# Adding residual and o projection sums in one PSUM bank ahead of the second layer norm

### Which function is being tuned?

```python
x = x + attention(_layernorm(x), ...)     # x: (4, 256, 512); 32 heads, 8 key heads of 128, rope, causal
#   out of the heads (4096 wide) @ _dequant(o_codes, o_scales) -> 512
x = x + ffn(_layernorm(x), ...)

def _layernorm(x, axis=-1, eps=1e-05):
    m = jnp.mean(x, axis=axis, keepdims=True)
    v = jnp.var(x, axis=axis, keepdims=True)
    return (x - m) / jnp.sqrt(v + eps)

gate = jnp.einsum('bsh,mh->bsm', x, W_gate)   # m = 1792
up = jnp.einsum('bsh,mh->bsm', x, W_up)
h = jax.nn.silu(gate) * up
out = jnp.einsum('bsm,hm->bsh', h, W_down)
```

### What does the change do?

TensorE puts the residual into one bank (`ps_s[1]`) by a product of the identity with it, ahead of the last group's outputs, and adds the blocks of the three sums to the same bank. Statistics and normalisation read this bank; ScalarE copies it to SBUF afterwards for the last residual addition. The square of the inverse deviation and its product with the half variance become one operation per tile. ScalarE casts the first four tiles of the down weights between loading its table and taking the root; GpSimd casts the other ten after the normalised rows are written.

```diff
-        sum_banks = [*ps_s, ps_u[2], ps_u[3]]
+        sum_bank = ps_s[1]
...
-        x2, row2, y_sb = x_res, raw_rows[0], raw_rows[1]
+        x2_copy, row2, y_sb = x_all[:, 1, :], raw_rows[0], raw_rows[1]
...
                 act.activation(table_probe[:, 2:3], eps_sb[:], ACT.Sqrt)
+                for m in range(DOWN_EARLY):
+                    act.wait_ge(d_down, 16 * DOWN_LOADED)
+                    copy(down_32[:, m, :], down_16[:, m, :]).then_inc(down_cast_act, 1)
                 root(TILES, 1)
...
+                act.wait_ge(ln_row, TILES + 2)
+                copy(x2_copy, sum_bank[:]).then_inc(f_rest, 1)
...
-                    dve.tensor_tensor(a, y, y, ALU.mult).then_inc(ln_chain, 1)
-                    dve.wait_ge(ln_chain, done + 3)
-                    dve.tensor_tensor(b, a, half, ALU.mult).then_inc(ln_chain, 1)
-                    dve.wait_ge(ln_chain, done + 4)
+                    for t in range(tiles):
+                        one = slice(t, t + 1)
+                        dve.scalar_tensor_tensor(out=b[:, one], in0=y[:, one], scalar=half[:, one], in1=y[:, one],
+                                                 op0=ALU.mult, op1=ALU.mult).then_inc(ln_chain, 1)
...
-                dve.wait_ge(d_own, 16)
-                for c in range(KT):
-                    dve.wait_ge(o_t, c + 1)
-                    dve.tensor_tensor(x2[:, kcols(c)], x_res[:, kcols(c)], sum_banks[c][:, 0:P], ALU.add).then_inc(f_x2, 1)
-                dve.wait_ge(f_x2, KT)
-                statistics(TILES, [x2])
+                dve.wait_ge(f_x2, 1)
+                statistics(TILES, [sum_bank[:]])
                 inverse_deviation(TILES, 1)
                 for i in range(2):
                     half = slice(i * HALF, (i + 1) * HALF)
-                    normalise(TILES, x2[:, half], row2[:, half])
+                    normalise(TILES, sum_bank[:, half], row2[:, half])
...
+                dve.wait_ge(f_rest, 1)
...
-                    dve.tensor_tensor(y_sb[:, half], x2[:, half], y_banks[i][:, 0:HALF], ALU.add).then_inc(f_y, 1)
+                    dve.tensor_tensor(y_sb[:, half], x2_copy[:, half], y_banks[i][:, 0:HALF], ALU.add).then_inc(f_y, 1)
...
-                pool.wait_ge(d_down, 16 * sum(len(part) for part in DOWN_LOADS))
-                for m in range(MT):
+                pool.wait_ge(d_down, 16 * DOWN_LOADED)
+                pool.wait_ge(ln_row, TILES + 2)
+                for m in range(DOWN_EARLY, MT):
                     cast_down(m)
...
+                pe.wait_ge(t_copy, of_pair(LAST, 1))
+                pe.wait_ge(d_own, 16)
+                pe.matmul(sum_bank[:], ident[:], x_res, start=True, stop=False)
                 for h in range(HPG):
                     output(LAST, h)
 
-                pe.wait_ge(t_copy, of_pair(LAST, 1))
-                outputs_read(LAST - 1, 3)
...
-                        mm = pe.matmul(sum_banks[c][:, 0:P], summed[:, c, :], ident[:], start=n == 0, stop=n == len(sums) - 1)
-                        if n == len(sums) - 1:
-                            mm.then_inc(o_t, 1)
+                        mm = pe.matmul(sum_bank[:, kcols(c)], summed[:, c, :], ident[:], start=False,
+                                       stop=(n, c) == (len(sums) - 1, KT - 1))
+                mm.then_inc(f_x2, 1)
...
                     if c == 0:
-                        pe.wait_ge(down_cast, MT)
+                        pe.wait_ge(f_rest, 1)
+                        pe.wait_ge(down_cast_act, DOWN_EARLY)
+                    if tiles[-1] >= DOWN_EARLY:
+                        pe.wait_ge(down_cast, tiles[-1] + 1 - DOWN_EARLY)
```

More of the change, by code:

```diff
@@ L57 @@
 DOWN_LOADS = [[slice(2 * c, 2 * c + 2) for c in part] for part in (range(4), range(4, 7))]
+DOWN_LOADED = sum(len(part) for part in DOWN_LOADS)
 DOWN_LAG = 1
+DOWN_EARLY = 4
 SCALE = P ** -0.5
@@ L128, in layer_kernel @@
         mv = sb("mv", [P, TILES + 1, 2], F32)
-        ln = sb("ln", [P, 6, TILES + 1], F32)
+        ln = sb("ln", [P, 5, TILES + 1], F32)
         k_codes = ring("k_codes", CODES, [P, KT, P], I32)
@@ L198, in layer_kernel @@
         ln_32, ln_hi, ln_lo = sem("ln_32"), sem("ln_hi"), sem("ln_lo")
-        k_cast, q_cast, wv_prod, o_cast, o_cast_last, o_cast_v, down_cast = (
-            sem(n) for n in ("k_cast", "q_cast", "wv_prod", "o_cast", "o_cast_last", "o_cast_v", "down_cast"))
+        k_cast, q_cast, wv_prod, o_cast, o_cast_last, o_cast_v, down_cast, down_cast_act = (
+            sem(n) for n in ("k_cast", "q_cast", "wv_prod", "o_cast", "o_cast_last", "o_cast_v", "down_cast", "down_cast_act"))
         m_chain, m_ones, m_mm = sem("m_chain"), sem("m_ones"), sem("m_mm")
@@ L210, in layer_kernel @@
         t_mm, t_copy, pv_mm, pv_hi, pv_lo = sem("t_mm"), sem("t_copy"), sem("pv_mm"), sem("pv_hi"), sem("pv_lo")
[L211 to L215, removed]
+        o_mm, o_zero, o_acc, o_scaled, o_sum = (
+            sem(n) for n in ("o_mm", "o_zero", "o_acc", "o_scaled", "o_sum"))
+        f_x2, f_rest, f_gate, f_up, f_silu, f_h, f_hi, f_lo, f_down, f_y_mm, f_y = (
+            sem(n) for n in ("f_x2", "f_rest", "f_gate", "f_up", "f_silu", "f_h", "f_hi", "f_lo", "f_down", "f_y_mm", "f_y"))
         def loaded(g, dmas, slots=CODES):
@@ L564, in inverse_deviation @@
                     own, norm = slice(first, first + tiles), first // TILES
-                    root, half, y, a, b, c = (ln[:, n, own] for n in range(6))
-                    done = 5 * norm
+                    root, half, y, b, c = (ln[:, n, own] for n in range(5))
+                    done = sum(3 + n for n in (TILES, 1)[:norm])
                     dve.wait_ge(ln_mv, first + tiles)
@@ L571, in inverse_deviation @@
                     dve.wait_ge(ln_chain, done + 2)
-                    dve.tensor_tensor(a, y, y, ALU.mult).then_inc(ln_chain, 1)
-                    dve.wait_ge(ln_chain, done + 3)
-                    dve.tensor_tensor(b, a, half, ALU.mult).then_inc(ln_chain, 1)
-                    dve.wait_ge(ln_chain, done + 4)
+                    for t in range(tiles):
+                        one = slice(t, t + 1)
+                        dve.scalar_tensor_tensor(out=b[:, one], in0=y[:, one], scalar=half[:, one], in1=y[:, one],
+                                                 op0=ALU.mult, op1=ALU.mult).then_inc(ln_chain, 1)
+                    dve.wait_ge(ln_chain, done + 2 + tiles)
                     dve.scalar_tensor_tensor(out=c, in0=b, scalar=1.5, in1=y, op0=ALU.add, op1=ALU.mult).then_inc(ln_chain, 1)
-                    dve.wait_ge(ln_chain, done + 5)
+                    dve.wait_ge(ln_chain, done + 3 + tiles)
                 def statistics(first, rows):
@@ L588, in normalise @@
                 def normalise(t, rows, to):
-                    dve.tensor_scalar(to, rows, mv[:, t, 0:1], ln[:, 5, t:t + 1], ALU.subtract, ALU.mult).then_inc(ln_row, 1)
+                    dve.tensor_scalar(to, rows, mv[:, t, 0:1], ln[:, 4, t:t + 1], ALU.subtract, ALU.mult).then_inc(ln_row, 1)
                 def product(out, codes, scale):
```

### Where does the old version spend its time?

One profiled execution on the slowest core, in us unless ns is written; L12 is line 12 of the kernel. 1 busy time (PEld: TensorE's weight loads), 2 busy tenths in 40 slices (PEclk: granted clock), 3 DMA queues, 4 the chain that ended last, 5 costly groups with the idle time before them and its releaser, 6 DMA issues.

```text
span 155.1 us, 3745 instructions; the slowest of 8 cores (148.9 to 155.1 us)
## 1 busy us (share of the span) xinstructions
PE 139.1 (90%) x1312; PEld 115.3 (74%) x1312; DVE 107.6 (69%) x363; ACT 99.6 (64%) x246; POOL 85.2 (55%) x100
## 2 busy tenths in 40 slices
PE   5859999999999899999998899996688967999992
PEld 4544535866788798888987888985477946999981
DVE  0840451987949999999999999986685884232332
ACT  3451526774879799999999799793588641233230
POOL 3015006899533798795996995999235995000000
PEclk9985555996999999999999999999959997799998
DMA  4889999999980069179495600707999600000002
GB/s 139 127 182 346 234 311 312 304 374 318 279 327 18 0 249 370 63 278 370 97 362 190 249 25 0 273 4 256 287 301 366 284 0 4 0 0 4 0 0 70
DMA packets 8818, 28.59 MB, mean 184 GB/s; under 512 B 1112, under 2 KB 2008, under 8 KB 7520
## 3 DMA queue, kind: packets, MB, share of 16 engines
q1 hardware_dynamic: 8800, 28.36, 56.6%
HBM read 28.10 MB, written 0.26 MB: 183 GB/s over the span
## 4 chain that ended last, share of the span: by engine, by line
PE 44%; POOL 19%; DVE 13%; issue 11%; ACT 7%; DMA 2%; DVEq 0%; SPq 0%; POOLq 0%; ACTq 0%
PE ps_u L1165 9%; PE ps_s L1064 6%; PE ps_u L952 4%; POOL roped L842 3%; POOL prob L849 3%; POOL turn L838 3%; DVE prob L697 3%; PE ps_u L1042 3%; PE ps_s L999 3%; PE ps_s L985 3%; PE ps_u L964 3%; PE ps_u L929 3%; POOL roped L830 2%; PE ps_pv L1193 2%; POOL out_t_pool L856 2%
## 5 line engine op out<-in xcount | busy, mean ns | idle before, releaser
L669 DVE SCALAR_TENSOR_TENSOR raw<-ps_u,unit_scale,raw 128x128 f32<-128x128 f32 x96 | 27.0, 341 | 6.8 <-ACT raw L406 5.9
L610 DVE SCALAR_TENSOR_TENSOR out_t<-ps_u,out_scale_m,out_t 128x128 f32<-128x128 f32 x84 | 22.9, 340 | 0.7 <-PE ps_u L1042 0.7
L1042 PE MATMUL ps_u<-heads_hi,wo 128*128 128x128 f16 x124 | 16.5, 222 | 1.9 <-ACT v_sb L362 1.0
L952 PE MATMUL ps_u<-xn_lo,wq 128*128 128x128 f16 x128 | 18.2, 231 | 0.0
L952 PE MATMUL ps_u<-xn_hi,wq 128*128 128x128 f16 x128 | 18.1, 231 | 0.0
L1042 PE MATMUL ps_u<-heads_lo,wo 128*128 128x128 f16 x124 | 16.5, 222 | 0.0
L658 DVE SCALAR_TENSOR_TENSOR raw_k<-ps_u,unit_scale,raw_k 128x256 f32<-128x256 f32 x24 | 11.5, 481 | 6.8 <-ACT raw_k L400 6.2
L952 PEld LDWEIGHTS ps_u<-xn_hi,wq 128*128 128x128 f16 x128 | 13.2, 104 | 3.8 <-issue 3.8
L964 PE MATMUL ps_u<-wv,xn 128*128 128x128 f32 x128 | 15.8, 277 | 0.2 <-issue 0.2
L421 ACT ACTIVATE prob<-prob,least 128x128 f32<-128x128 f32 (+1 forms) x32 | 14.2, 446 | 2.5 <-DVE least L682 1.8
L964 PEld LDWEIGHTS ps_u<-wv,xn 128*128 128x128 f32 x128 | 14.9, 192 | 0.9 <-issue 0.8
(11 more groups left out here) (146 smaller groups left out, 354.1 us busy)
## 6 DMA issues: line engine op xcount, KB each, us to landing
q_codes<-qc SPq DMA_DIRECT2D x16, 512.0 KB, 9.7
o_codes<-oc SPq DMA_DIRECT2D x8, 1024.0 KB, 6.4
k_codes<-kc SPq DMA_DIRECT2D x8, 256.0 KB, 9.1
v_codes<-vc SPq DMA_DIRECT2D x8, 256.0 KB, 9.8
down<-wd SPq DMA_DIRECT2D x7, 256.0 KB, 7.3
q_codes<-wg SPq DMA_DIRECT2D x1, 1792.0 KB, 12.6
up<-wu SPq DMA_DIRECT2D x1, 1792.0 KB, 17.4
x_all<-x SPq DMA_DIRECT2D x2, 256.0 KB, 3.2
```

The source lines that it names most:

```text
L610: dve.scalar_tensor_tensor(out=out_t[:, c, :], in0=out_bank(g, h)[:, kcols(c)], scalar=out_scale_m[:, c, HPG * g + h:HPG * g + h + 1], in1 ...
L669: dve.scalar_tensor_tensor(out=row, in0=halves_of(ps_u[Q_BANK[h]][:, kcols(k)]), scalar=unit_scale[:, g, 1 + h, k:k + 1], in1=row, op0=ALU ...
L952: mm = pe.matmul(halves_of(ps_u[Q_BANK[h]][:, kcols(k)]), wq[g % RING][:, h, k, :], halves_of(part[:, k, :])[:, :, 0:EARLY], start=part is ...
L1042: mm = pe.matmul(halves_of(out_bank(g, h)[:, kcols(c)]), wo[n][:, h, kcols(c)], part[n][:, h // 2, :, h % 2, :], start=part is heads_hi, s ...
```

### How fast was the old version?

| What | Value |
|---|---|
| Median of 2 runs | 157.13 us (156.77 and 157.49) |
| Profiled execution, device time | 156.97 us |
| Its span, slowest core (core 3) | 155.1 us |
| Spans of the 8 cores | 148.9 to 155.1 us |
| Mean granted TensorE clock of the cores | 0.908 (core 3) to 0.954 (core 1) |
| PE, DVE, ACT, POOL busy on core 3 | 139.1, 107.6, 99.6, 85.2 us |
| Last sum by the chain that ended last | 123.4 us |
| First gate product by that chain | 130.06 us |

### What did the forecast say?

The prediction took a serial stretch to bound the kernel: VectorE's chain to the second layer norm, then TensorE's filler products. An earlier gate start and regained clock gave 157.1 - 2.1 - 1.4 = 153.6 us, range 152.0 to 155.5 us.

### Faster or slower?

The kernel now takes 154.27 us (median of 11 executions, 153.09 to 155.72), against 156.89 us before (10 executions). The profiled execution took 152.88 us; its slowest core is core 1 with a span of 150.8 us.

What follows compares the result with a forecast made beforehand.

Steps and rivals of the forecast that it cites:

- The additions of the residual: Ahead of the second layer norm: the residual skips four VectorE additions that end 0.45 us after the last sum, -0.45 us.
- The operations on one column: VectorE's chain: without GpSimd's casts beside them they run faster than 0.55 us each, and one of three goes, -1.4 us.
- The normalisation: Second layer norm: 0.65 us per half becomes 0.4 us from PSUM without GpSimd; -0.3 us first half, -0.5 us both.
- The start of the gate products: After the second layer norm: VectorE ready near 126.2 us, filler products bind, first gate product about 2.1 us earlier.
- The clock: First gate products, 130 to 135 us: granted clock 0.66 costs 1.7 us; most returns on the slowest cores, -1.4 us.
- The added work: Residual product (about 0.9 us) in TensorE pauses, four ScalarE casts (about 0.5 us each) and a ScalarE copy: nearly free.
- The rival for slower: Output tail, root, filler products and clock (1.7 us lost) all go badly: about 159 us; slower by over 2%, chance 0.01.

### Why was the prediction right?

The forecast was 153.6 us, with a range of 152.0 to 155.5 us, for a kernel that took 157.13 us; measured were 154.27 us, against 156.89 us before, a ratio of 0.9805 (0.9738 to 0.9872). The time lies in the range. Whether the gain is over 2% (given a chance of 0.60) or under it (0.39) stays open, as the interval holds both. The main cause is what it named: VectorE's chain ahead of the second layer norm, held up by GpSimd's casts, had made TensorE late, and the pause had cost TensorE its clock. With the timing of the casts alone put into the kernel before, the stretch from the first sum product to the first gate product shrank from 8.9 to 7.1 us on all cores, where the whole change gives 6.96 us, and the kernel took 153.52 us against 156.45 us.

**The additions of the residual (forecast: 0.45 us less).** The statistics begin 3.26 us after the first sum product before (121.15 to 124.41 us) and 2.93 us after (120.38 to 123.31 us). That is 0.33 us. The forecast counted from the last sum to the end of the additions and left out that the statistics wait in turn for the last product.

**The operations on one column (forecast: 1.4 us less).** 1.82 us became 0.45 us: 1.37 us. The reason given, GpSimd's casts beside them, holds. With the casts moved and nothing else, each of the three took 0.16 us. With the casts left beside the shorter chain, the last operation took 0.55 us. The timeline of the kernel before, core 3 (the third of them is L576 at 127.12 us, 0.55 us):

```profile
125.68 0.16 DVE L570 RECIPROCAL ln<-ln 128x1 f32<-128x1 f32 x1 [0.17 <-ACT ln L457]
125.88 0.63 DVE L572 TENSOR_TENSOR ln<-ln 128x1 f32<-128x1 f32 x1
126.54 0.55 DVE L574 TENSOR_TENSOR ln<-ln 128x1 f32<-128x1 f32 x1
...
128.44 0.44 PE L1049 MATMUL ps_s<-ident,raw 128*128 128x128 f32 x2 [1.80 <-DVE raw L589]
```

The ends show how the casts did it: GpSimd's fourteen casts take 8.23 us from 121.82 us on, so one ends every 0.588 us, at 126.52, 127.11 and 127.70 us, and the three operations end at 126.51, 127.09 and 127.67 us. Each ended with a cast, and the same holds on the other cores. A reciprocal and a multiplication with constants on the same column, which have one tensor input, took 0.15 to 0.17 us with or without casts. The Trainium skill, "SBUF — State Buffer", section "Who interferes with whom", says that a VectorE instruction with two SBUF inputs contends with a GpSimd instruction that reads SBUF, and that whoever issues first gets the port pair that both share for its whole instruction. The ends agree with it: 0.58 us apart, where a cast takes 0.588 us.

**The normalisation (forecast: 0.5 us less, 0.3 us for the first half).** It went from 1.30 to 1.00 us for both halves, 0.3 us less, and so by 0.15 us for the first half. This is the step that was wrong in size and in reason: 0.4 us a half was taken from an operation of twice the columns that also reads PSUM, and 0.5 us was measured; and that GpSimd's absence would help it was wrong. From PSUM it takes 1.00 us with the casts beside it and without. From SBUF it takes 1.30 us with them and 0.73 us without; a nearer row for the latter stood in the trace of the kernel before, whose first norm took 0.54 us for 512 columns from SBUF with GpSimd idle. So reading the bank shields the normalisation from GpSimd, but with GpSimd idle it is 0.27 us slower than the SBUF it replaced. The Trainium skill, "VectorE: DVE Perf Modes", section "Why PSUM operands drop a tier", has an f32 operand in PSUM hold an operation to the single rate; 1.00 against 0.73 us points the same way.

**The start of the gate products (forecast: 2.1 us earlier, bound by the filler products).** It is 1.95 us earlier on every core. The forecast's 2.1 us was the sum of what VectorE saves (0.45 + 1.4 + 0.3 us), though it had the filler products bind, and they end where they did before. Its own bound gives less: with the filler products ending 1.8 us ahead of the old start of the transposes, the transposes begin 1.8 us earlier, and the 0.17 us for which the second of them had waited for its half goes as well, 1.95 us in all, as measured. After the change the filler products end at 125.86 us and the transposes begin at 125.89 us. VectorE's first half was ready at about the same moment and not 0.4 us sooner, as the additions and the normalisation gave back less than forecast: with four filler products fewer the stretch from the first sum product to the first gate product stayed at 6.96 to 6.98 us on the cores that kept their clock.

**The sum took the halves as one.** Bank and fused operation without moved casts shorten the stretch from the first sum product to the first gate product by 1.51 us, the moved casts alone by 1.80 us, both together by 1.95 us. Either half takes away most of what GpSimd did to the chain, the one by asking fewer things of SBUF, the other by keeping GpSimd away. The forecast priced only the whole, where its terms follow each other in time, so the overlap didn't spoil it; read as prices of the parts, its terms would have misled. The kernel before with only the casts moved took 153.52 us, no more than the 154.27 us of the whole change; the two were not timed side by side, so no run shows that bank and fused operation bring time beyond the moved casts.

**The clock (forecast: 1.4 of 1.7 us back).** The mechanism is right. Before, TensorE waited 1.8 us for the normalised rows, then four cores of eight, the slowest two among them, took 5.2 to 5.4 us for the first 64 gate products, at a granted clock down to 0.50 in stretches of 2 us; after, all eight took 3.73 us. With the pause merely filled by four more dummy products and the slow chain left as it was, all eight took 3.73 us and the kernel 154.94 us against 156.45 us, ratio 0.9855 (0.9754 to 0.9955). With the pause put back into the changed kernel by four dummy products fewer, four of eight were slow again, at 4.6 to 5.2 us. On a core that lost its clock there, 1.5 to 1.6 us come back, and nothing on the others. The forecast took nearly the whole of it for the time of the kernel, 2.1 + 1.4 = 3.5 us. Measured, the ratio of 0.9805 makes it 3.1 us of 156.89 us, with 2.0 to 4.1 us by its interval, so a shortfall isn't shown; the medians of all executions moved by 2.6 us. If there is one, a likely reason is that the slowest core isn't always one that loses its clock here: after the change the cores of one execution still reach their sum products between 117.2 and 120.4 us, from what happens to their clocks earlier. That was not isolated.

**The added work (forecast: nearly free).** From the end of the last product of values to the first sum product the chain of waits shows 3.97 us on core 1 before and 4.04 us after, though a residual product of 0.91 us now stands in it: it fills a time in which that chain had run through ScalarE before. ScalarE's four casts took 2.17 us in its wait for the statistics and held back the root by about 0.1 us (aggregated at 124.23 us, root from 124.33 us; with no casts on ScalarE the root began 0.03 us behind). GpSimd's ten casts end at 132.5 us, and no down product waits for them.

**The rival for slower** had the residual product delay the outputs by its full 0.9 us, ScalarE's casts hold back the root by 0.5 us, the filler products swallow VectorE's gain, and the clock fall again. Measured were under 0.1 us, 0.1 us, a gain of 1.95 us that the filler products left, and no fall at the gate products on any core.

### What carries over to other kernels?

Look at the smallest operations of a serial chain: a one-column operation at 0.55 us that takes 0.16 us elsewhere in the same trace is waiting for something, and if its end falls on the end of another engine's instruction again and again, that instruction is the one to move in an experiment. Move that other work behind the chain, or give the chain operands that don't meet it; either alone brought most of the gain here, and both together little more. And when a chain leaves TensorE idle, price the clock apart from the wait, core by core: it can come back by filling the pause alone.

### What did the runs show of the hardware that had not been expected?

- Inputs and shape both count when a VectorE operation meets GpSimd's casts: on one column, operations with two tensor inputs in SBUF took 0.26 to 0.72 us beside them and 0.16 to 0.22 us without, those with one 0.15 to 0.17 us in both. On 256 columns of f32, the normalisation (one tensor input) from SBUF took 0.65 us beside them and 0.37 us without, from PSUM 0.50 us in both.
- How long such an operation waits depends on where in a cast it comes: the same instruction took 0.26 to 0.28 us on seven cores and 0.72 us on the eighth of one execution, and moved that core's first gate product by 0.45 us.
- The fused operation with the same column as both tensor inputs and another as scalar took 0.22 us with GpSimd idle, the plain ones 0.16 us.
- A TensorE pause of 1.75 to 1.8 us was followed by a fall of the granted clock to 0.50 on four cores of eight, in the kernel before and in the changed one with fewer filler products; pauses of 0.3 to 0.5 us, and of 0.9 us on one core, were followed by none.
